# GNN attention kernel: part of the biases moved to VectorE, masked gathers left out, one tile of rows in every sixteen supers fetched by ScalarE

**Trace summary.** How to read it: one execution, slowest core, us unless ns; L and a number is a source line. 1 busy time by engine, 2 the same in 40 slices (tenths; PEclk the granted TensorE clock), 3 DMA queues, 4 the chain that set the end, 5 groups by cost and what they waited for, 6 DMA issues and landing times.

```text
span 2106.1 us, 37800 instructions
## 1 busy us (share of the span) xinstructions
PE 1599.5 (76%) x10024; PEld 1289.2 (61%) x10024; DVE 1006.6 (48%) x2244; ACT 438.4 (21%) x1194; POOL 1573.3 (75%) x1675
## 2 busy tenths in 40 slices
PE   6997777877777777777777777778777777777775
PEld 3666666666666666566666566566666565666664
DVE  5454544444444444454455455445444444544443
ACT  3442111112112111112112121111111121111111
POOL 7767777777777777777777777777777777777775
PEclk9999877677777778777787777777777777777776
DMA  7523333333333333333333333333333333333332
GB/s 176 136 74 86 95 94 89 94 89 94 94 88 93 94 89 94 92 89 93 93 90 94 93 93 89 93 94 93 88 93 88 94 93 91 90 93 94 87 87 64
DMA packets 240690, 197.28 MB, mean 94 GB/s; under 512 B 146758, under 2 KB 212506, under 8 KB 240462
## 3 DMA queue, kind: packets, MB, share of 16 engines
q0 software_dynamic: 53248, 106.54, 19.9%
q1 hardware_dynamic: 186675, 89.62, 16.2%
q10 hardware_dynamic: 664, 0.13, 0.1%
HBM read 179.67 MB, written 16.42 MB: 93 GB/s over the span
## 4 chain that ended last, share of the span: by engine, by line
SPq 45%; DMA 18%; issue 17%; POOL 8%; PE 8%; DVE 3%; ACTq 0%; ACT 0%; POOLq 0%; DVEq 0%
DMA out<-out_win 18%; SPq L315 16%; SPq L308 9%; SPq L312 9%; POOL acc L407 7%; SPq L324 6%; SPq L298 4%; PE bank_pair L884 4%; DVE out_win L789 2%; PE bank_pair L881 2%; POOL kv L407 1%; PE wide L868 1%; SPq L323 0%; PE bank_pair L938 0%; DMA attr<-in_edge_attr 0%
## 5 line engine op out<-in xcount | busy, mean ns | idle before, releaser
L407 POOL DMA_INDIRECT acc<-kv_table,idx_slot x1200 | 1132.7, 944 | 375.8 <-issue 361.2
L407 POOL DMA_INDIRECT kv<-kv_table,idx_slot x384 | 362.3, 943 | 117.7 <-issue 114.9
L789 DVE TENSOR_TENSOR out_win<-wide,x_win 128x64 f32<-128x64 f32 x208 | 46.7, 225 | 838.7 <-DMA out<-out_win 788.2
L930 PE MATMUL wide<-ident,attr 128*128 128x128 f32 x832 | 188.6, 367 | 235.5 <-DMA attr<-in_edge_attr 233.2
L938 PE MATMUL bank_pair<-w_edge,attrT 128*128 128x128 f32 x1664 | 361.7, 385 | 0.0
L938 PEld LDWEIGHTS bank_pair<-w_edge,attrT 128*128 128x128 f32 x1664 | 310.2, 279 | 73.8 <-issue 73.8
L988 PE MATMUL wide<-msg,onehot 128*64 128x64 f32 x1664 | 157.6, 245 | 224.4 <-DVE msg L769 223.7
L973 PE MATMUL bank_pair<-q_win,onehotT 128*128 128x128 f32 x1664 | 299.0, 340 | 0.2 <-issue 0.2
L988 PEld LDWEIGHTS wide<-msg,onehot 128*64 128x64 f32 x1664 | 127.8, 153 | 265.4 <-issue 234.7
L973 PEld LDWEIGHTS bank_pair<-q_win,onehotT 128*128 128x128 f32 x1664 | 286.8, 259 | 0.4 <-issue 0.4
L930 PEld LDWEIGHTS wide<-ident,attr 128*128 128x128 f32 x832 | 120.0, 181 | 264.6 <-DMA attr<-in_edge_attr 213.1
(11 more groups left out here) (100 smaller groups left out, 1350.8 us busy)
## 6 DMA issues: line engine op xcount, KB each, us to landing
attr<-in_edge_attr SPq DMA_DIRECT2D x208, 256.0 KB
acc<-kv_table,idx_slot POOLq DMA_INDIRECT x1200
q_win<-q_table SPq DMA_DIRECT2D x416, 16.0 KB
x_win<-in_x SPq DMA_DIRECT2D x416, 16.0 KB
out<-out_win SPq DMA_DIRECT2D x416, 16.0 KB
kv<-kv_table,idx_slot POOLq DMA_INDIRECT x384
kv_table<-kvq_out SPq DMA_DIRECT2D x10, 560.0 KB
q_table<-kvq_out SPq DMA_DIRECT2D x10, 280.0 KB
```

The costliest lines, as they stand in the source:

```text
L407: pool.indirect_dma_start(kv[k][:, t, :], None, kv_table, bass.IndirectOffsetOnAxis(idx_slot[k][:, t:t + 1], 0)).then_inc(kv_gathered[k], 16)
L930: last = nc.tensor.transpose(attrT_ps[:, g, :], attr[s].rearrange("p h g f -> p (h g f)")[:, 2 * g * F:2 * (g + 1) * F], ident[:])
```

**Old kernel.**

- time, median of 3 runs: 2107.68 us (2107.28 to 2108.73)
- the profiled execution: 2107.94 us, span 2106.1 us
- TensorE busy: 1599.5 us, 76% of the span
- VectorE busy: 1006.6 us, 48%
- ScalarE busy: 438.4 us, 21%
- GpSimd busy: 1573.3 us, 75%
- longest waits: VectorE for stores of out_win 788.2 us; GpSimd's gathers for issue 361.2 us

**Task.**

```python
h = jnp.maximum(_layernorm(x, axis=-1), 0.0)
Qh = (h @ WQ + bQ).reshape(n, H, D)
Kh = (h @ WK + bK).reshape(n, H, D)
Vh = (h @ WV + bV).reshape(n, H, D)
Eh = (edge_attr @ WE + bE).reshape(-1, H, D)
score = Kh[src] * Qh[dst] * inv_sqrt_d * Eh
score = jnp.exp(jnp.clip(score.sum(-1, keepdims=True), -5.0, 5.0))
msg = Vh[src] * score
out = x + jax.ops.segment_sum(msg, dst, num_segments=n).reshape(n, H * D)
```

**Patch.** Of each five (or, for the early supers, four) pairs, pairs 1 and 3 no longer get their biases from TensorE: VectorE adds them as it moves the pair out of PSUM, from biases spread once over the partitions, and its order of work in the node stage changes. The last super is laid out by column in its first half, so that three of its eight tiles are masked entirely and not gathered. Of slot 14, once in each of twelve rounds of sixteen supers, GpSimd leaves out tile 7; ScalarE loads 128 source numbers, reads them into registers ten at a time in thirteen supers, and issues one plain DMA for each row, three after the PSUM copies, three after the exponential and four after the carry copies. The loads of edge attributes go from SyncE to ScalarE, right after the copy that frees their buffer, and SyncE reads its window bases two at a time without a bounds check.

```diff
--- before
+++ after
...
+REPEATED = OVERLAP - (G - 1) * P
+LAST_TILES = [(G - 1) * HALVES] + list(range(1, G * HALVES, HALVES))
...
+ROW_SLOT, ROW_TILE = 14, TILES - 1
+ROWS = 10
+ROW_TURNS = -(-P // ROWS)
...
+VECTOR_PAIRS = [1, 3]
+
+
+def pairs_kept(c, a=0):
+    by_vector = len(VECTOR_PAIRS) * c + sum(v < a for v in VECTOR_PAIRS)
+    return FIRST_PAIR[c] + a - by_vector, by_vector
...
-            eng.dma_start(rows[FULL - lead:GP, GQ - 1, :], arr[TAIL:E].rearrange("(r e) -> r e", e=GROUP)).then_inc(loaded, 16)
+            with nc.allow_non_contiguous_dma("the repeated edges by column"):
+                eng.dma_start(rows[FULL - lead:GP - 1, GQ - 1, :].rearrange("r (p g) -> r p g", g=G),
+                              arr[TAIL:E - GROUP].rearrange("(o g p) -> o p g", o=1, g=G)).then_inc(loaded, 16)
+            eng.dma_start(rows[GP - 1:GP, GQ - 1, :], arr[E - GROUP:E].rearrange("(r e) -> r e", e=GROUP)).then_inc(loaded, 16)
...
+        def load_attr(eng, first_edge, s):
+            eng.dma_start(attr[s].rearrange("p h g f -> p h (g f)"),
+                          edge_attr[bass.ds(first_edge, SUPER), :].rearrange("(h p g) f -> p h (g f)", h=HALVES, g=G)
+                          ).then_inc(attr_loaded[s], 16)
+
+        def load_last_attr(eng, s):
+            eng.dma_start(attr[s][:, 0, :, :], edge_attr[TAIL:E - GROUP, :].rearrange("(g p) f -> p g f", p=P)).then_inc(attr_loaded[s], 16)
+            eng.dma_start(attr[s][:, 1, :, :].rearrange("p g f -> p (g f)"),
+                          edge_attr[E - GROUP:E, :].rearrange("(p g) f -> p (g f)", g=G)).then_inc(attr_loaded[s], 16)
+
+        def looped_tiles(k):
+            return [t for t in range(TILES) if k != ROW_SLOT or t != ROW_TILE]
+
+        def load_row_idx(eng, sup):
+            rows = src[bass.ds(sup * SUPER + GROUP, GROUP)].rearrange("(o p g) -> o p g", o=1, g=G)[:, :, G - 1]
+            with nc.allow_non_contiguous_dma("the sources of one tile"):
+                eng.dma_start(row_idx[:], rows).then_inc(row_idx_loaded, 16)
+
+        def row_numbers(eng, engine, i, k):
+            sup, row = UNROLL * i + ROW_SLOT, ROWS * k
+            if k == 0:
+                eng.wait_ge(row_idx_loaded, 16 * i)
+                eng.sem_inc(fetch_begun, 1)
+                eng.wait_ge(msg_done, sup - UNROLL + 1)
+                eng.sem_inc(fetch_begun, 1)
+            return nc.values_load_multi_w_load_instructions(
+                row_idx[:, row:min(row + ROWS, P)], engines=(engine,), min_val=0, max_val=N - 1,
+                skip_runtime_bounds_check_because="src holds row numbers of x")[1]
+
+        def fetch_rows(eng, k, nodes, part_of):
+            row = ROWS * k
+            for r in range(part_of[0], min(part_of[1], len(nodes))):
+                eng.dma_start(kv[ROW_SLOT][row + r:row + r + 1, ROW_TILE, :], kv_table[bass.ds(nodes[r], 1), :]).then_inc(rows_fetched, 16)
...
             def window_bases(sup):
-                return [sp.value_load(base_i[0:1, bass.ds(HALVES * sup + h, 1)], min_val=0, max_val=N - WINDOW) for h in range(HALVES)]
+                return nc.values_load_multi_w_load_instructions(
+                    base_i[0:1, bass.ds(HALVES * sup, HALVES)], engines=(mybir.EngineType.SP,), min_val=0, max_val=N - WINDOW,
+                    skip_runtime_bounds_check_because="clamped to 0 .. N - WINDOW on VectorE")[1]
 
...
                 base = window_bases(sup)
-                sp.wait_ge(attrT_done, sup - 1)
-                load_attr(first_edge, s)
                 sp.wait_ge(qe_done, sup - 1)
                 load_q(base, s)
...
-            def gather(sup, k, slot_used):
+            def gather(sup, k, slot_used, cols=range(TILES)):
                 pool.wait_ge(idx_staged, sup + 1 - EARLY)
                 if slot_used:
                     pool.wait_ge(msg_done, sup + 1 - UNROLL)
 
                 pool.sem_inc(gather_begun, 1)
-                for t in range(TILES):
+                for t in cols:
...
-                with pool.Fori(1, NITER) as i:
+                with pool.Fori(1, NITER - 1) as i:
                     for k in range(UNROLL):
-                        gather(UNROLL * i + k, k, True)
+                        gather(UNROLL * i + k, k, True, looped_tiles(k))
+                for k in range(UNROLL - 1):
+                    gather(NSUPER - UNROLL + k, k, True, looped_tiles(k))
+                gather(NSUPER - 1, UNROLL - 1, True, LAST_TILES)
...
                 for a in range(PAIRS):
-                    pair = FIRST_PAIR[c] + a
-                    act.wait_ge(rows_done, pair + 1)
-                    nc.scalar.copy(kvq_out[:, s, 2 * a:2 * a + 2, :],
-                                   node_ps[pair % NODE_BUFS][0:NP, :, 0:3 * F]).then_inc(rows_copied, 1)
+                    if a not in VECTOR_PAIRS:
+                        pair = FIRST_PAIR[c] + a
+                        act.wait_ge(rows_done, pair + 1)
+                        nc.scalar.copy(kvq_out[:, s, 2 * a:2 * a + 2, :],
+                                       node_ps[pair % NODE_BUFS][0:NP, :, 0:3 * F]).then_inc(rows_copied, 1)
...
+            for s in range(2):
+                load_attr(act, s * SUPER, s)
+
+            def turned(sup, k, slot_used, ahead=True, last=False):
                 act.wait_ge(attrT_done, sup + 1)
                 if slot_used:
                     act.wait_ge(e_done, sup - 1)
                 nc.scalar.copy(attrT[k % 2][:], attrT_ps).then_inc(attrT_copied, 1)
+                if last:
+                    load_last_attr(act, k % 2)
+                elif ahead:
+                    load_attr(act, (sup + 2) * SUPER, k % 2)
...
+            ROW_PARTS = [(0, 3), (3, 6), (6, ROWS)]
+
             with act.If(any_outside(act) < 1):
+                for s in range(2):
+                    act.wait_ge(kv_stored[s], 32 * (NCHUNK // 2))
+                load_row_idx(act, UNROLL + ROW_SLOT)
                 for k in range(UNROLL):
                     turned(k, k, k >= 2)
                     if k > 0:
                         weights(k - 1, k == 1)
                         carry_on(k - 1)
-                with act.Fori(1, NITER) as i:
+                with act.Fori(1, NITER - 1) as i:
                     for k in range(UNROLL):
                         turned(UNROLL * i + k, k, True)
+                        nodes = row_numbers(act, mybir.EngineType.Activation, i, k) if k < ROW_TURNS else []
+                        fetch_rows(act, k, nodes, ROW_PARTS[0])
                         weights(UNROLL * i + k - 1, False)
+                        fetch_rows(act, k, nodes, ROW_PARTS[1])
                         carry_on(UNROLL * i + k - 1)
+                        fetch_rows(act, k, nodes, ROW_PARTS[2])
+                        if k == ROW_TURNS:
+                            load_row_idx(act, UNROLL * (i + 1) + ROW_SLOT)
...
+            def keep_bias():
+                dve.wait_ge(bias_spread, 1)
+                nc.vector.tensor_copy(b_kvq[:], idx_ps[:, 0:3 * F]).then_inc(bias_kept, 1)
+                dve.wait_ge(bias_kept, 1)
+
+            def add_rows(c, a):
+                s = c % 2
+                if c >= 2 and a == VECTOR_PAIRS[0]:
+                    dve.wait_ge(kv_stored[s], 32 * (c // 2))
+                    dve.wait_ge(q_stored[s], 32 * (c // 2))
+                pair = FIRST_PAIR[c] + a
+                dve.wait_ge(rows_done, pair + 1)
+                nc.vector.tensor_tensor(kvq_out[:, s, 2 * a:2 * a + 2, :], node_ps[pair % NODE_BUFS][0:NP, :, 0:3 * F],
+                                        b_kvq[0:NP, None, :].to_broadcast([NP, 2, 3 * F]), ALU.add).then_inc(rows_added, 1)
...
+            for c in range(NALL + 4):
+                if 2 <= c <= NALL + 1:
+                    scale(c - 2)
+                if c == 2:
+                    split_biases()
+                turn = c - FIRST_TURN - 3
+                if 0 <= turn < GQ:
+                    keep_index(src_idx, turn, turn)
+                elif GQ <= turn < 2 * GQ:
+                    keep_index(dst_rel, turn, turn - GQ)
+                if c == 4:
+                    keep_bias()
+                if c >= 4:
+                    keep(c - 4, VECTOR_PAIRS[0])
                 if c < NALL:
                     centre(c)
+                if c >= 4:
+                    keep(c - 4, VECTOR_PAIRS[1])
...
+                elif fetches is not None and k == ROW_SLOT:
+                    dve.wait_ge(kv_gathered[k], 16 * (TILES - 1) * fetches + 16 * TILES)
+                    dve.wait_ge(rows_fetched, 16 * P * fetches)
                 else:
-                    dve.wait_ge(kv_gathered[k], 16 * TILES * rounds)
-                stage_idx(sup + UNROLL, k)
+                    dve.wait_ge(kv_gathered[k], 16 * (TILES * rounds - missing))
+                if not missing:
+                    stage_idx(sup + UNROLL, k)
...
-                    for blk in range(2):
+                        wait_kept(pe, *kept_at(pair - NODE_BUFS + 1))
```

(111 more changed lines are left out.)

57 lines of the change are left out of this document (26 added, 31 removed).

**Predicted.** The prediction took GpSimd's gathers to bound the kernel from about 1884 us to the end. Its terms summed to 2107.7 - 18.7 (gathers) - 6 (node stage) = 2083 us, range 2068 to 2110.

**Outcome.** The edit saved 1.4% of the run time.

The changed kernel takes 2078.9 us, the median of 4 runs (2078.35 to 2079.3), where the kernel before took 2107.5 us beside it: a ratio of 0.9864 (95% interval 0.9849 to 0.9878), 28.6 us less. The forecast was 2083 us.

The account below looks back on a forecast made before the run.

Parts of the forecast that it names:

- The bound: From about 1884 us to the end, GpSimd's gathers bound the kernel: eight gathers of 1.25 us, a 10.0 us step.
- The gathers: GpSimd drops one gather in each of 12 rounds and three in the last super: 15 x 1.25 = 18.7 us.
- The node stage: Before the kv_table store, 20 of 50 bias pairs dropped; about half of 13 us, 6 us, off GpSimd's wait.
- Keeping up: In supers with fetches, ScalarE is busy 8.5 us, under the limit; SyncE comes below it too.
- a limit of 9.2 us: The time a super may take if the kernel is to end at 2083 us, node stage ending at about 166 us.
- The forecast's strongest way to be wrong: Fetches cost 0.48 us each on ScalarE; supers with fetches take 11 us, the kernel about 2300 us; slower overall 0.21.

**Why the prediction was right, and where its terms were off.**

**The main cause.** The kernel is 28.6 us faster because GpSimd's unbroken sequence of row gathers, one each 1.249 us, sets the end of the kernel, and the change made that sequence shorter and let it start earlier. In the traces the last gather moved from 2091.1 to 2061.7 us: 15 gathers fewer give 18.7 us, the first table gather at 103.9 instead of 113.96 us gives 10.05 us, and a shorter wait for the first free slot 0.65 us, together 29.4 us of the 29.6 us between the two traced executions. Runs that undo one part show the same in time: with the row fetches back on GpSimd the kernel took 2093.5 us (+14.6), with all biases back on TensorE 2090.3 us (+11.4), with the three masked gathers back 2081.3 us (+2.4); 28.4 us in all. That this meets 28.6 us so closely is partly luck, since the four runs with all biases on TensorE lay between 2089.1 and 2093.6 us.

**The bound was named rightly although the chain of waits named another.** Before, SyncE's queue had 45% of the chain that ended last, and VectorE waited 788 us for stores. Yet that chain only decided when VectorE met GpSimd, not when GpSimd finished: VectorE caught up with the gathers 1884 us into the kernel, and from there each super took eight gathers. With SyncE's relief alone in the old kernel (edge attributes loaded by ScalarE, window bases read two at a time) the time was 2108.75 us, no change (ratio 1.0007, 0.9997 to 1.0016), while the waits for stores fell to 77 us and those for gathers rose to 392 us. With the relief taken out of the changed kernel the time was 2079.2 us, the same as with it.

**The gathers: right.** 15 x 1.25 = 18.7 us was forecast and is what the sequence shows. Of the 3.75 us for the last three, 0.75 us were hidden in the traces and about 1.3 us by the medians, since VectorE's own work bounds a last super with five gathers.

**The node stage: right in kind, too small.** The forecast took 6 us, about half of the dropped bias products, because VectorE might hold up TensorE. The half was a guess, and its reason did not hold: TensorE had no wait for VectorE's additions in the first 100 us. A pair without its bias saved 0.72 us on TensorE, the last store of the table went out 15.25 us earlier, and GpSimd's whole wait of 10.4 us for it disappeared. The gain was capped by GpSimd's own gathers of x, which end right where its table gathers now begin; the other 5 us of the earlier store brought nothing to it. This term, 6 instead of 10.05 us in the trace (11.4 us by the run with all biases on TensorE), is nearly all of the difference between 2083 and 2078.9 us.

**Keeping up: right, but the order decided and not the sum.** The forecast added up ScalarE's work in a super with fetches to 8.5 us, under a limit of 9.2 us. Its fetches were priced at 0.29 us each and its register loads at 0.27 us a value. Measured, a fetch takes 0.235 us of issue but 0.39 us from one to the next (both at the median), and ten values are loaded in 1.19 us: the fetches were dearer and the values cheaper than told. With the forecast's 2.5 us of ScalarE's own work, and 0.41 us for the load of edge attributes, which its sum left out although ScalarE takes it over, that is about 8.0 us. The Trainium skill (DMA: Bandwidth & Descriptors, section "Latency and other measured facts") gives a `tensor_load` a floor of about 600 ns; the TENSOR_LOAD instructions of this case took 268 ns for one value and 473 ns for two at the median, so the measurement decides. Ten values in one load cost 0.12 us each on ScalarE's queue, where one alone cost 0.27 us on SyncE's. With the fetches in three groups VectorE had 234 us of waits for gathers left, a little over 1 us a super. The forecast's strongest way to be wrong, ScalarE taking 11 us in supers with fetches and about 2300 us in all, is real in another form: with all ten fetches in one group ahead of the exponential these supers took 12.0 us, and the kernel 2402.7 us. The work of ScalarE was the same there (0.235 us a fetch, 1.19 us a load of ten values); its order decided, and VectorE's waits for the exponential rose from 197 to 697 us. The prediction weighed the sum of ScalarE's work against the period, and mentioned the order only in passing.

**What to carry to other kernels.**

Look for the engine whose sequence of work has no gap but its own issue time: its first start and its count of instructions can give the end, even where the chain of waits spends most of its length elsewhere. A consumer's wait for stores may only decide when it meets that engine. When work is moved to an engine in a cyclic chain, place it in pieces where that engine would wait anyway; in three pieces the delay from the same ten row loads a super stayed within the slack of VectorE, and in one piece they cost over 300 us.

**What the runs showed of the hardware.**

A plain DMA of one 512-byte row at an address from a register takes 0.235 us of ScalarE's queue, and ten in a row 4.08 us. The Trainium skill (DMA: Bandwidth & Descriptors, section "Issuing engine by pattern") gives indirect transfers to GpSimd; here ScalarE took one tile in 128 with such plain loads, at about 128 x 0.4 = 51 us of its queue for the 1.25 us of a gather, which paid here because the delay that it caused fell into VectorE's waits.

TensorE's mean granted clock from 400 to 1000 us, between the levels of 1.2 and 2.4 GHz, was 0.70 of full speed with the fetches in one group and 0.80 with the change, and TensorE's wait for messages ahead of their sums was 158 and 89 us in that stretch. These waits alone do not tell the clock: with the row fetches back on GpSimd they were 159 us, and the clock was 0.80, as the line of that run for this stretch shows (busy time of TensorE, its weight loads, VectorE, ScalarE and GpSimd, then the clock, the share of the DMA engines and GB/s).

```profile
400.00:1000.00 600.00, 424.98 (x2893) 351.26 (x2893) 286.68 (x642) 115.89 (x320) 453.39 (x482) 0.80 0.35 91
```

What set the lower clock stays open, and whether it lengthened a super beyond the delay of the fetches was not tried by itself.
